# Two GpSimd additions between any two gathers, each gather's rows added alone

**Trace summary.** How to read it: one execution, slowest core, us unless ns; L and a number is a source line. 1 busy time by engine, 2 the same in 40 slices (tenths; PEclk the granted TensorE clock), 3 DMA queues, 4 the chain that set the end, 5 groups by cost and what they waited for, 6 DMA issues and landing times.

```text
span 829.7 us, 20855 instructions
## 1 busy us (share of the span) xinstructions
PE 775.8 (93%) x5904; PEld 451.7 (54%) x5904; DVE 715.8 (86%) x684; ACT 683.5 (82%) x5282; POOL 652.9 (79%) x1190
## 2 busy tenths in 40 slices
PE   0399988999999999999999999999999999999998
PEld 0245444565555655556555555555555655555556
DVE  0279997889998899989999899898999899998992
ACT  0058996899879997799887998799977998789984
POOL 6776888888888888888888888888888888886000
PEclk9889999999999999999999999999999999999999
DMA  4545111111111111111111111111111111110000
GB/s 133 177 128 165 26 25 23 22 24 23 24 24 24 24 24 23 25 24 24 23 26 22 24 24 24 23 25 24 23 24 23 23 24 23 26 23 18 1 3 0
DMA packets 19971, 28.77 MB, mean 35 GB/s; under 512 B 8968, under 2 KB 9616, under 8 KB 18960
## 3 DMA queue, kind: packets, MB, share of 16 engines
q0 software_dynamic: 16384, 16.81, 10.2%
q1 hardware_dynamic: 3472, 10.63, 3.8%
HBM read 27.40 MB, written 0.01 MB: 33 GB/s over the span
## 4 chain that ended last, share of the span: by engine, by line
POOL 52%; PE 24%; issue 14%; DMA 5%; DVE 3%; POOLq 1%; ACT 0%; DVEq 0%
POOL gathered L322 37%; POOL x_half L292 11%; PE m_ps L662 8%; PE m_ps L646 6%; DMA gathered<-in_tbl,idx 5%; POOL x_fold L302 4%; PE acc L676 3%; PE tr L587 3%; DVE prod L490 1%; PE tr L568 1%; PE m_ps L587 1%; DVE z_turned L523 1%; DVE turned_act L515 1%; PE tr L601 1%; POOLq L291 0%
## 5 line engine op out<-in xcount | busy, mean ns | idle before, releaser
L424 ACT ACTIVATE turned_act<-turned_act 128x64 f32<-128x64 f32 x2560 | 611.9, 246 | 3.1 <-DVE turned_act L515 3.1
L322 POOL DMA_INDIRECT gathered<-in_tbl,idx x512 | 489.4, 956 | 100.7 <-issue 39.7
L424 ACT ACTIVATION_READ_ACCUMULATOR turned_act<-turned_act 128x1 f32 x2560 | 492.1, 192 | 0.0
L490 DVE TENSOR_TENSOR prod<-m_ps,x_t 128x1024 f32<-128x1024 f32 x256 | 308.1, 1217 | 25.4 <-PE m_ps L648 25.2
L646 PE MATMUL m_ps<-x_t,k_sb 64*128 64x256 f32 x1024 | 269.4, 390 | 4.5 <-DVE turned_dve L515 2.6
L648 PE MATMUL m_ps<-x_t,k_sb 64*128 64x256 f32 x1024 | 269.8, 390 | 0.0
L662 PE MATMUL m_ps<-k_sb,x_t 64*128 64x512 f32 x1024 | 258.3, 611 | 1.3 <-DVE turned_dve L515 0.7
L646 PEld LDWEIGHTS m_ps<-x_t,k_sb 64*128 64x128 f32 x1024 | 184.6, 188 | 115.8 <-issue 77.8
L515 DVE TENSOR_TENSOR turned_act<-m_ps,gathered 128x1024 f32<-128x1024 f32 x160 | 192.7, 1217 | 16.3 <-POOL x_half L292 6.3
L648 PEld LDWEIGHTS m_ps<-x_t,k_sb 64*128 64x128 f32 x1024 | 184.4, 188 | 0.0
L676 PE MATMUL acc<-prod,sel 128*32 128x256 f32 x2048 | 138.1, 387 | 0.6 <-DVE prod L490 0.5
(11 more groups left out here) (37 smaller groups left out, 158.9 us busy)
## 6 DMA issues: line engine op xcount, KB each, us to landing
gathered<-in_tbl,idx POOLq DMA_INDIRECT x512
k_sb<-in_kmat SPq DMA_DIRECT2D x7, 1024.0 KB, 4.8
w_sb<-in_w SPq DMA_DIRECT2D x1, 1280.0 KB
k_sb<-in_kmat SPq DMA_DIRECT2D x2, 256.0 KB, 3.5
k_sb<-in_kmat SPq DMA_DIRECT2D x1, 512.0 KB, 5.0
w_sb<-in_w SPq DMA_DIRECT2D x1, 512.0 KB
idx<-in_ids SPq DMA_DIRECT2D x1, 256.0 KB, 2.7
z_sb<-in_dense_t SPq DMA_DIRECT2D x8, 16.0 KB, 1.9
```

The costliest lines, as they stand in the source:

```text
L322: nc.gpsimd.indirect_dma_start(out=gathered[:, t, G % GR, f * D:(f + 1) * D], out_offset=None, in_=tables[2 * (STAGES - 1 - a) + f], in_of ...
L424: last = nc.scalar.activation(row, row, ACT.Copy, accum_out=z_turned[:, q % 2, t, 16 * c + n:16 * c + n + 1])
L490: nc.vector.tensor_tensor(prod[:, r % PR, :, :].rearrange("p u (e n) -> p u e n", e=2), m_ps[:, p % MR, :, :].rearrange("p u (e n) -> p u ...
```

**Timings so far.**

| what | value |
|---|---|
| median of three runs | 830.76 us (830.48 to 831.42) |
| the profiled execution: its own time | 831.53 us |
| the profiled execution: its span | 829.7 us |
| TensorE matmul busy | 775.8 us (93%) |
| VectorE busy | 715.8 us (86%) |
| ScalarE busy | 683.5 us (82%) |
| GpSimd busy | 652.9 us (79%) |
| of it the 512 gathers | 489.4 us, mean 956 ns |
| of it 448 halvings | 117.3 us, mean 262 ns |
| of it 224 folds | 57.3 us, mean 256 ns |
| GpSimd busy from 765 us to the end | 0 us |

**Task.**

```python
e = jnp.stack([tbl_0[ids[:, 0]], ..., tbl_31[ids[:, 31]]], axis=1)    # 2048 x 32 x 64
II, JJ = np.triu_indices(32, k=1)
z = jnp.sum(e, axis=-1)
outer = jnp.einsum('bpd,pde,bpe->bp', e[:, II, :], kernels, e[:, JJ, :])
z = jnp.concatenate([z, outer], axis=1)
h = jnp.concatenate([z, dense_ctx], axis=1)
h = jnp.maximum(h @ W_top1 + b_top1, 0.0)
h = jnp.maximum(h @ W_top2 + b_top2, 0.0)
y = h @ W_top3
```

**Modification.** Every gather, those of the first part too, gets a `halve` and a `fold` of its own; a fold handles one gather's 16 results instead of two gathers' 32. The consumers of the first part wait for the counts of these additions, where they waited for the landings, and VectorE sums 16 numbers a row there too. The multiplication steps keep their order.

```diff
             def halve(k):
...
                 pool.wait_ge(gather_landed[k % IN_FLIGHT], (k // IN_FLIGHT + 1) * 16)
-                if k < FIRST_K:
-                    return
-                if k >= FIRST_K + GATHERS:
-                    pool.wait_ge(x_folded, (k - GATHERS - FIRST_K) // 2 + 1)
+                if k >= GATHERS:
+                    pool.wait_ge(x_folded, k - GATHERS + 1)
                 nc.gpsimd.tensor_tensor(x_half[:, t, f, :], at[:, 0:D // 2], at[:, D // 2:D], ALU.add).then_inc(x_halved, 1)
-            def fold(j):
-                G, t = divmod(j, TILES)
-                if 2 * j < FIRST_K:
-                    return
-                pool.wait_ge(x_halved, 2 * j + 2 - FIRST_K)
-                if t == 0:
+            def fold(k):
+                G, n = divmod(k, GATHERS)
+                t, f = divmod(n, 2)
+                pool.wait_ge(x_halved, k + 1)
+                if n == 0 and G >= GR:
                     pool.wait_ge(x_summed, G - GR + 1)
-                nc.gpsimd.tensor_tensor(x_fold[:, G % GR, t, :, :], x_half[:, t, :, 0:D // 4],
-                                        x_half[:, t, :, D // 4:D // 2], ALU.add).then_inc(x_folded, 1)
+                nc.gpsimd.tensor_tensor(x_fold[:, G % GR, t, f, :], x_half[:, t, f, 0:D // 4],
+                                        x_half[:, t, f, D // 4:D // 2], ALU.add).then_inc(x_folded, 1)
...
                 if k >= IN_FLIGHT:
                     halve(k - IN_FLIGHT)
-                if k > IN_FLIGHT and (k - IN_FLIGHT) % 2 == 0:
-                    fold((k - IN_FLIGHT) // 2 - 1)
+                if k > IN_FLIGHT:
+                    fold(k - IN_FLIGHT - 1)
                 if n == 0 and G >= GR:
                     pool.wait_ge(tr_filled, place_of_stage(q - 1, a))
-                    if q == 1:
-                        pool.wait_ge(x_summed, G - GR + 1)
-                    else:
-                        pool.wait_ge(x_halved, (G - GR + 1) * GATHERS - FIRST_K)
+                    pool.wait_ge(x_halved, (G - GR + 1) * GATHERS)
...
             def sum_x(q, a, n):
                 G = q * STAGES + a
-                if q == 0:
-                    for landed in gather_landed:
-                        dve.wait_ge(landed, (G + n) * GATHERS // IN_FLIGHT * 16)
-                    nc.vector.tensor_reduce(z_nat[:, 0, :, 2 * a:2 * a + 2],
-                                            gathered[:, :, G % GR, :].rearrange("p t (f n) -> p t f n", n=D),
-                                            axis=AX.X, op=ALU.add).then_inc(x_summed, 1)
-                    return
-                dve.wait_ge(x_folded, (G + n - STAGES) * TILES)
+                dve.wait_ge(x_folded, (G + n) * GATHERS)
...
             def transpose(q, a):
                 G, n = q * STAGES + a, STAGES_AT_ONCE[q]
-                if q == 0:
-                    for landed in gather_landed:
-                        pe.wait_ge(landed, (G + n) * GATHERS // IN_FLIGHT * 16)
-                else:
-                    pe.wait_ge(x_halved, (G + n) * GATHERS - FIRST_K)
+                pe.wait_ge(x_halved, (G + n) * GATHERS)
```

More of the change, by code:

```diff
@@ L258, in dlrm_tower @@
         LAST = NQ - 1
-        FIRST_K = STAGES * GATHERS
         def place(what, q, n):
@@ L325, in _ @@
                 ).then_inc(gather_landed[k % IN_FLIGHT], 16)
-            for k in range(NQ * STAGES * GATHERS - IN_FLIGHT, NQ * STAGES * GATHERS, 2):
-                fold(k // 2 - 1)
+            for k in range(NQ * STAGES * GATHERS - IN_FLIGHT, NQ * STAGES * GATHERS):
                 halve(k)
-                halve(k + 1)
-            fold(NQ * STAGES * TILES - 1)
+                fold(k - 1)
+            fold(NQ * STAGES * GATHERS - 1)
         @block.sync
@@ L496, in turned_product @@
                 p, first = q * NS + STEP_OF[q]["turned", i], COLS * TURNED[c][0]
-                if t == 0 and q == 0:
-                    for landed in gather_landed:
-                        dve.wait_ge(landed, (first + COLS) * GATHERS // IN_FLIGHT * 16)
-                elif t == 0:
-                    dve.wait_ge(x_halved, (q * STAGES + first + COLS) * GATHERS - FIRST_K)
+                if t == 0:
+                    dve.wait_ge(x_halved, (q * STAGES + first + COLS) * GATHERS)
                 dve.wait_ge(step_done, p + 1)
```

**After the run.** The kernel now needs 5.8% more time.

| kernel | median | runs | ratio to before (95% interval) |
|---|---|---|---|
| before | 830.73 us | 830.26 to 831.57, 8 runs | 1 |
| after the change | 879.24 us | 876.59 to 879.57, 8 runs | 1.0577 (1.0565 to 1.0588) |

The change made the kernel 48.5 us slower. The page of the kernel after: the span, the busy time of each engine, three rows of the 40 slices, and the chain that ended last.

The account below looks back on a forecast made before the run. The prediction took GpSimd's rhythm from gather to gather to bound the kernel: 831 us before, plus 36 for the later parts, plus 11 for the first part, minus 3 for slack, about 875 us, range 858 to 889 us.

Parts of the forecast that it names:

- That GpSimd bounds the kernel: Around the change, GpSimd's gather rhythm sets the time: 1.495 us a gather, gaps its own 0.16 us, no buffer waits.
- The new slot, estimated at 1.575 us: Gather to gather on GpSimd with two additions: 1.60 us less 0.02 to 0.03 us for the halved fold width.
- the rival that the prediction named: GpSimd's half-width fold costs in proportion to elements, slot shrinks to 1.495 us, about 831 us; within 0.2%: chance 0.03.
- The later parts, 36 us forecast for their 448 gathers: Second to eighth parts on GpSimd: 448 x (1.575 - 1.495), about 36 us more.
- The first part, 11 us forecast: First part's 64 gathers on GpSimd: about 101 us at 1.575 us, against about 90 us before; about 11 us more.
- GpSimd's waits in the first part for gathered rows to land: Landing waits included in the first part's about 90 us should mostly vanish under the longer slots.
- The slack of 3 us: TensorE and VectorE had gained a little slack on GpSimd towards the end; using it up takes back 3 us.
- the sum of 875 us: Whole kernel: 831 + 36 + 11 - 3, about 875 us, range 858 to 889 us.
- 811 us forecast: GpSimd's end after the change: near 811 instead of 764 us.

**Why the prediction was right, and where its terms were off.**

The main cause is GpSimd's rhythm. Two additions behind every gather make the slot (the time from gather to gather) 1.57 us, where slots with one and two additions took turns before at 1.495 us on average and the first part's bare gathers, those without an addition between them, came 1.25 us apart; GpSimd finished 47.8 us later (763.1 to 810.9 us), and the span grew by 48.0 us. Undoing parts of it shows that this is the cause and not only a companion: the first part's additions alone cost 18.7 us, the later parts' alone 30.3 us, both together 48.5 us, and with one addition behind each gather, which sums only half of every row, the loss was gone (824.3 us). Letting TensorE and VectorE wait in the first part for the gathered rows to land again, and not for the additions, with GpSimd's work kept, changed nothing (878.9 us).

Point by point:

- **That GpSimd bounds the kernel** was right. The gaps before its gathers were its own 0.16 us, and the other engines waited for it once or twice in every part. Giving it less work per gather made the kernel faster only by 6.4 us, because TensorE's own pace comes next: 95.2 us a part, against the 96.2 us on average that GpSimd set before. TensorE's busy share of 99% told that it was near its limit, and not that it set the pace; about 1 us a part was all there was to win, while the 4.5 us by which GpSimd's 100.4 us a part after the change exceed its 95.9 us before are lost in full.
- **The new slot, estimated at 1.575 us,** was 1.569 us. The narrower fold gave back 32 ns of its 256 ns, the slot 0.03 us, slightly above the 0.02 to 0.03 us that the prediction allowed. The Trainium skill ("GPSIMD Engine Reference", sections "1. Specifications" and "3.1 Elementwise") gives about 2.6 cycles for an element of a two-input addition and a clock of 1.2 GHz, by which 16 elements fewer would save an estimated 35 ns; the trace agrees, with its 32 ns. By the measured times the elements are the small part of such an addition: 16 of them still take 224 ns, and two narrow folds cost 448 ns where one wide one cost 256 ns. This answers the rival that the prediction named, a fold whose cost is in proportion to its elements and a time of about 831 us.
- **The later parts, 36 us forecast for their 448 gathers,** gave 31.4 us. The slot difference was taken as 0.080 us and was 0.070 us in the traces (705.8 - 674.3 over 448 gathers).
- **The first part, 11 us forecast,** gave 16.4 us. This is the term that was mis-sized most. The time it needs after was forecast well (101 us; measured 105.1 - 3.7 = 101.4 us from the first gather on). The time before was not: the prediction took the last bare gather, at 92.53 us, for the end of the first part's 64, but the first four gathers of the second part are bare too, since the additions follow their gather by four. Gather 64, counted from 0, the first of the second part, starts at 88.8 us, so the old first part took 85.1 us and not 90.
- **GpSimd's waits in the first part for gathered rows to land** were to "mostly vanish" under the longer slots. They fell by more than half, but not to nothing: before, the first part took about 5 us more than 64 free slots of 1.25 us (85.1 against 80.0 us), and after, two long slots (2.13 and 3.06 us, at 1.57 us when free) waste 2.0 us.
- **The slack of 3 us, which the other engines were thought to have against GpSimd at the end and which was taken back,** was none. From GpSimd's last addition to the end of the span it is 66.6 us before and 66.8 us after; from the third part to the last of the kernel before, some transposes, products or sums still waited for GpSimd in each part, by 0.5 to 2.2 us, so the other engines had not fallen behind it and there was nothing to use up.

Forecast less measured, the terms are off by -5.4 us (first part), +4.6 us (later parts) and -3.2 us (slack); that the first two nearly cancelled was luck, and the sum of 875 us lies 4 us under the 879.2 us measured mostly for the slack that was not there.

**TensorE's lower clock** does not explain the loss. In one part after the change the granted clock averaged 0.97 and TensorE was busy for 95.0 of 100.4 us, having waited for GpSimd; before it was 1.00 in a part of 95.9 us. The drop came with a wait: in that part TensorE stood still for 3.65 us, until an addition came at 273.4 us, and from about 272 to 278 us the granted clock was 0.50, the lower level of 1.2 GHz, and 1.00 (2.4 GHz) again from 279 us on. Over the run TensorE's matmuls were busy for 793.7 us instead of 775.8 us. But the kernel behind GpSimd's end took the same time, and GpSimd, which sets that end, waited for TensorE or VectorE almost nowhere in the later parts: two slots of 2.2 us among 448 are all that stands out.

**What to carry to other kernels.**

When an engine never waits, count the time from one of its repeated instructions to the next, gaps included, and multiply; here this told which engine sets the pace and forecast the size of the loss, while busy shares pointed to another engine. That the sum also met the new end of that engine within a microsecond (811 us forecast, 810.9 us measured) was luck: two errors of about 5 us cancelled. Small additions on GpSimd were paid mostly by the instruction here: one over two results (256 ns) is better than two over one each (448 ns), and the regularity of the slots was worth nothing as their mean grew. To find where a stretch begins, count the instructions instead of reading it off a change in their look, which can lag by the depth of the pipeline.

**What the hardware showed unexpectedly.**

The first addition behind a gather costs less than it takes. Bare gathers come 1.25 us apart with 0.30 us of idle time before each. With one 16-wide addition (231 ns) the slot is 1.37 us, so it adds only 0.12 us, because the idle time before the gather falls to 0.16 us. The second, 16-wide too, adds 0.17 us to the 1.40 us of a slot with one 32-wide addition.

Some slots are long for no reason that these traces show: in the kernels with two additions in all or some slots the ones behind gathers 112 and 332, counted from 0, took 2.2 to 2.6 us, before and after the change alike. The slots behind gathers 222 and 442 were longer too, by 0.05 to 0.13 us, so these places lie 110 gathers apart. With one addition all four were normal. What they wait for stays open; they are too few to matter here.
